# A two-layer recurrent block on one core: expert choice made per batch, token lists fetched by one gather, half stacks, respaced first-part events

## The chip, the cores and the metric

One core of a Trainium2 chip runs one program. The metric is the device time of one execution in microseconds (us), the median of several runs.

## The reference

Input: 8 batches of 512 tokens with 128 features. Two layers stand one behind the other, each `x = x + s * silu(f)`:

```python
xn = layernorm(x)
s  = linear_attention(xn)   # 16 heads, feature dim 16, (q.k)**2 instead of softmax, value dim 8, causal
f  = swiglu_ffn(xn)         # hidden 384, weights are integers / 127
x  = x + s * silu(f)
xn = layernorm(x)
s  = softmax_attention(xn)  # 16 query heads, 4 key heads, head dim 8, rope, causal, low-rank projections
f  = moe_ffn(xn)            # rms norm; softmax over 8 experts, the best one alone; 128 -> 512 -> 128, times its score
x  = x + s * silu(f)
```

## The kernel before

The work is a list of turns of 40 steps. A function per engine walks the same turns and steps and issues its own instructions, with semaphores between the engines. The **first part** (turns -1 to 8) does layer 1: turn t holds the scores of batch t, and parts of batches t-1, t+1 and t+2. The **second part** runs 9 turns behind it: its turn -2 lies in turn 7 and its turn -1 in turn 8 of the first part, and its turns 0 to 7 hold the exponentials (L1197) of batches 0 to 7 and the row maxima (L1573) of the batch after.

In the first part `first_events` says at which step of a turn TensorE makes each small product (`XN_AT, QK_AT, GATE_AT, UP_AT, ...`). All of these products pass through one ring of two PSUM banks (`misc`) in the order of `MISC_USES`; `take` makes TensorE wait until the use two places back has been read. So a product that follows too soon waits for a ScalarE or VectorE reading: the up product (L809) for `gated` (L1298), the query and key products (L796) for `rest_of` (L1280).

The scores of the first part are exact bf16 products: queries and keys are split in three parts (ScalarE L1107, VectorE L1280, GpSimd L1734 and L1737 in `parts23`), and `stack1` (L612, SP queue) copies them into 96-row stacks, 16 rows and 8 heads for each DMA (128 KB): 12 DMAs for each half of the heads (g = 0 for step 20 of the turn before, g = 1 for step 0). `scores1` (L755) waits for all 12 at its steps 0 and 20. For batch 0 the 6 key copies are issued from ScalarE (`stack_first_keys`, L1114). In the second part `stack` (L676) does the same with 24 smaller DMAs of 64 and 16 KB for a batch.

The expert choice waits for the end of the first part. In turn -1 and 0 of the second part VectorE computes, for all 4096 tokens at once, logits, best expert, a prefix sum over 32 blocks and the row of each token in an expert-sorted table (`route_scales` to `route_score`, lines 1470 to 1547). Then 32 steps (13 to 39 every second one, and 0 to 17 of turn 1) each normalise 128 tokens (L1637, L1638) and GpSimd scatters the rows to DRAM (`sort`, L1864). From step 21 of turn 1 the SP queue fetches the weights and the sorted rows of each of 39 tiles (`fetch_tile`, L694 to L696), 128 tokens of one expert. A tile is turned (L1029), multiplied by W1 (L1036), passed through silu, multiplied by W2 (L1044), and scattered to its tokens (L1870). `tile_step` spreads the 39 tiles over steps 66 to 310 counted from turn 0. When all of it is done, a tail loads the expert outputs of 8 batches (L729), and goes over ScalarE (`tanh_y`, L1249), VectorE (`combine`, L1707 and L1711), GpSimd (`add`, L1912) and the output DMA (L732), batch by batch.

```python
            def take(kind, b, k):
                n = MISC_AT[kind, b, k]
                if n >= MISC_BANKS:
                    wait_read(pe, *MISC_USES[n - MISC_BANKS])
                return misc_bank_of(kind, b, k)

def tile_step(k):
    return FIRST_TILE + k * (LAST_TILE - FIRST_TILE) // (TILES - 1)
```

## Time and profile before

| | |
|---|---|
| median of 3 runs | 931.84 us (931.79 to 932.18) |
| profiled execution | 933.6 us, of it the span of the instructions 931.8 us |
| TensorE matmul busy | 762.5 us, 82% of the span |
| VectorE / ScalarE / GpSimd busy | 556.9 / 467.5 / 426.9 us |
| mean granted TensorE clock | 0.914 of 2.4 GHz |
| expert tiles | 39 |

The profile shows for each instruction its engine, its source line, its duration, and what ended the idle time of the engine before it. L755 is line 755 of the kernel before. A group `out<-in` names the buffers. PE is TensorE, DVE VectorE, ACT ScalarE, POOL GpSimd; SPq, ACTq and POOLq are the queues from which DMAs are issued.

### The profile page before, as it was taken

The page shows a single profiled execution, that of the slowest core. Times are in us where ns is not written, and L with a number is a line of the kernel's source. Part 1 is how long each engine was busy: PE and PEld are TensorE (multiplying, and loading weights), DVE is VectorE, ACT ScalarE, POOL GpSimd, SP SyncE. Part 2 cuts the span into 40 slices and gives each one's busy share as a digit, 9 for nine tenths or more (in the row PEclk, how much of TensorE's full clock was granted, in tenths as well). Part 3 has the DMA queues.
Part 4 walks back from the last instruction along what each step waited for, and adds up shares of the span by engine and source line. Part 5 has one row for each costly group of instructions (what it writes and reads, how often), then busy time and mean ns, then how long its engine had stood idle before and what let it go on. Part 6 is the DMA issues. An engine that isn't in the chain of part 4 may idle for free.

```text
span 931.8 us, 15977 instructions
## 1 busy us (share of the span) xinstructions
PE 762.5 (82%) x5531; PEld 385.9 (41%) x5531; DVE 556.9 (60%) x1335; ACT 467.5 (50%) x912; POOL 426.9 (46%) x601
## 2 busy tenths in 40 slices
PE   3488898999999998788768858989898989888860
PEld 1224343434343443344333425555555555454430
DVE  4234636353535343367879847778887876775326
ACT  1366666666666655511344434555545544554651
POOL 4454444444444344435456843544545353423325
PEclk9689999999999999895778879999999988999975
DMA  3996955555555555326022153252534324222133
GB/s 80 123 156 74 183 69 69 69 69 69 69 68 68 68 70 68 43 99 152 4 40 51 36 131 103 66 119 75 106 124 96 104 69 100 93 96 93 65 91 90
DMA packets 78256, 79.69 MB, mean 86 GB/s; under 512 B 9511, under 2 KB 70929, under 8 KB 78176
## 3 DMA queue, kind: packets, MB, share of 16 engines
q1 hardware_dynamic: 75040, 73.66, 42.2%
q0 software_dynamic: 2272, 4.22, 1.6%
q10 hardware_dynamic: 864, 0.79, 0.8%
q8 instruction: 45, 0.74, 0.4%
q14 instruction: 35, 0.29, 0.1%
HBM read 13.37 MB, written 9.34 MB: 24 GB/s over the span
## 4 chain that ended last, share of the span: by engine, by line
PE 52%; DVE 15%; issue 11%; POOL 9%; ACT 8%; SPq 3%; DMA 1%; ACTq 0%; POOLq 0%; DVEq 0%
PE av_er L771 8%; PE ring_mr_pv L990 6%; PE ring_mr_pv L755 6%; DVE ffn_stack L1573 4%; PE misc L1044 4%; PE misc L1036 4%; PE av_er L971 3%; PE misc L809 3%; PE misc L796 3%; PE ring_mr_pv L949 3%; PE misc L817 2%; PE ring_mr_pv L945 2%; ACT squares_experts L1093 2%; DVE parts_rows L1612 2%; SPq L676 2%
## 5 line engine op out<-in xcount | busy, mean ns | idle before, releaser
L1093 ACT ACTIVATE squares_experts<-ring_mr_pv 128x512 f32<-128x512 f32 x320 | 186.4, 602 | 150.3 <-PE ring_mr_pv L755 147.2
L1197 ACT ACTIVATE q_stack_probs<-av_er 128x512 f32<-128x512 f32 x320 | 174.7, 592 | 90.1 <-PE av_er L971 88.9
L1573 DVE TENSOR_REDUCE ffn_stack<-ring_mr_pv 128x1 f32<-128x512 f32 (+3 forms) x352 | 206.7, 633 | 18.8 <-PE ring_mr_pv L949 16.7
L1748 POOL TENSOR_SCALAR_AFFINE_SELECT squares_experts<-squares_experts 128x640 f32<-128x640 f32 (+2 forms) x192 | 86.6, 483 | 194.0 <-ACT squares_experts L1093 194.0
L755 PE MATMUL ring_mr_pv<-q_stack_probs,k_stack_tiles 96*128 96x512 bf16 (+3 forms) x512 | 118.7, 308 | 11.6 <-DMA q_stack_probs<-parts_rows 11.6
L945 PE MATMUL ring_mr_pv<-mask,ident_b 64*128 64x128 bf16 (+2 forms) x704 | 111.2, 259 | 9.6 <-DVE ffn_stack L1573 8.1
L1845 POOL TENSOR_SCALAR_AFFINE_SELECT q_stack_probs<-q_stack_probs 128x512 f32<-128x512 f32 x128 | 82.7, 672 | 66.2 <-ACT q_stack_probs L1197 65.7
L771 PE MATMUL av_er<-squares_experts,v_ones_stack 128*32 128x512 f32 (+3 forms) x1024 | 98.8, 459 | 6.1 <-POOL squares_experts L1748 6.1
L1870 POOL DMA_INDIRECT expert_out<-sg_tile_out,squares_experts x39 | 39.4, 1011 | 134.4 <-DVE sg_tile_out L1628 132.7
L755 PEld LDWEIGHTS ring_mr_pv<-q_stack_probs,k_stack_tiles 96*128 96x128 bf16 x512 | 42.1, 100 | 118.0 <-ACT squares_experts L1093 52.8
L809 PE MATMUL misc<-xnT_tanh,ffn_stack 128*128 128x512 f32 x96 | 52.3, 626 | 15.7 <-DVE ffn_stack L1298 13.8
L1214 ACT ACTIVATE xnT_tanh<-parts_rows 128x512 f32<-128x512 f32 x39 | 24.6, 630 | 70.3 <-DVE parts_rows L1612 70.3
L1280 DVE TENSOR_TENSOR prep_project<-misc,parts_rows 128x512 f32<-128x512 f32 x32 | 22.0, 689 | 55.4 <-ACT parts_rows L1107 55.4
L1321 DVE COPY av_sb<-av_er 128x512 f32<-128x512 f32 x32 | 21.9, 683 | 54.7 <-PE av_er L771 54.1
L971 PE MATMUL av_er<-prep_project 50*128 50x512 bf16 x120 | 46.9, 408 | 8.5 <-ACT q_stack_probs L1197 4.6
L945 PEld LDWEIGHTS ring_mr_pv<-mask,ident_b 64*128 64x128 bf16 x704 | 42.3, 98 | 27.5 <-DVE ffn_stack L1573 19.0
L1044 PE MATMUL misc<-k_stack_tiles 128*128 128x128 f32 x312 | 47.0, 297 | 5.6 <-DVE ffn_stack L1581 2.5
L971 PE MATMUL av_er<-ffn_stack 50*128 50x512 bf16 x120 | 41.5, 397 | 11.9 <-ACT q_stack_probs L1197 9.4
L1298 DVE SCALAR_TENSOR_TENSOR ffn_stack<-ffn_stack,misc 128x512 f32<-128x512 f32 x24 | 16.5, 687 | 55.9 <-ACT ffn_stack L1121 55.9
L796 PE MATMUL misc<-xnT_tanh,prep_project 128*128 128x512 f32 x64 | 38.5, 692 | 11.2 <-DVE prep_project L1280 7.1
L1044 PEld LDWEIGHTS misc<-k_stack_tiles 128*128 128x128 f32 x312 | 41.7, 207 | 14.4 <-issue 8.7
L1036 PE MATMUL misc<-squares_experts,k_stack_tiles 128*128 128x128 f32 x312 | 45.4, 290 | 0.5 <-DVE ffn_stack L1581 0.5
(209 smaller groups left out, 1389.4 us busy)
## 6 DMA issues: line engine op xcount, KB each, us to landing
k_stack_tiles<-squares_experts SPq DMA_DIRECT2D x39, 578.0 KB, 3.3
q_stack_probs<-parts_rows SPq DMA_DIRECT2D x96, 128.0 KB, 4.6
k_stack_tiles<-parts_rows SPq DMA_DIRECT2D x90, 128.0 KB, 6.8
sorted_rows<-nobody SPq DMA_DIRECT2D x1, 2515.5 KB, 21.2
squares_experts<-sorted_rows SPq DMA_DIRECT2D x39, 64.5 KB, 3.1
prep_project<-prep_project SPq DMA_DIRECT2D x36, 64.0 KB
ffn_stack<-prep_project SPq DMA_DIRECT2D x36, 64.0 KB
x_all<-L_attn_hidden_states SPq DMA_DIRECT2D x8, 256.0 KB, 9.4
```

The costliest lines, as they stand in the source:

```text
L755: last = pe.matmul(ring[:, n % RING, col:col + w], k_stack1[0:PARTS * FD, h, P * j:P * j + P], q_stack1[0:PARTS * FD, h, P * j:T], start=T ...
L771: last = pe.matmul(av[32 * hh:32 * hh + 32, c % 2, P * j:T], v_ones1[:, j, 4 * c + hh, :], squares[:, c % 2, slot, col:col + T - P * j], s ...
L809: pe.matmul(bank, gate_up_T[:, (NC if kind == "up" else 0) + u], xnT[:, b % 2], start=True, stop=True)\
L945: pe.matmul(bank[:, :, keys - P:keys], ident_b[row:row + 64, half], mask[row:row + 64, half, None, :].to_broadcast([64, heads, P]), start= ...
L971: pe.matmul(er[:, n % ER].rearrange("p (h q) -> p h q", h=KH), k_stack[b % SBUFS][rows, g % 2, P * j:P * j + P], q_stack[b % SBUFS][rows, ...
L1036: last = pe.matmul(bank[:, P * c:P * c + P], w_tile[:, k % TRING, P * c:P * c + P], tileT[:], start=(c == 0), stop=True, skip_group_check= ...
L1044: last = pe.matmul(bank[:, 0:D], hid[:, c], w_tile[:, k % TRING, FE + D * c:FE + D * c + D], start=(c == 0), stop=(c == EC - 1))
L1093: nc.scalar.activation(squares[:, c % 2, slot], ring[:, n % RING], ACT.Square)\
L1197: nc.scalar.activation(probs[:, u % 2, group_at(n)].rearrange("p h q -> p (h q)"), er[:, n % ER], ACT.Exp, scale=EXP_SCALE).then_inc(exp_d ...
L1573: nc.vector.tensor_reduce(maxima[:, i, h0:h0 + heads], mr[:, (MB * b + n) % MR, 0:heads * keys].rearrange("p (h k) -> p h k", h=heads), AX ...
L1748: g.affine_select(out=view, in_=view, compare_op=ALU.is_ge, fill=0.0, base=0, pattern=pattern, channel_multiplier=-1).then_inc(masked1.sem, 1)
L1845: g.affine_select(out=view, in_=view, compare_op=ALU.is_ge, fill=0.0, base=0, pattern=[[0, KH], [1, P]], channel_multiplier=-1).then_inc(m ...
```

## The change

1. **Half stacks.** `stack1` issues every copy as two of 64 KB, one for 4 heads: 24 DMAs where there were 12. For batch 0 the first four heads go first, and `scores1` waits for them alone (`first_in`).
2. **Events of the first part respaced:** other steps for the products, `gated` two steps after its product instead of one.
3. **Choice per batch.** In the first part, batch t-1 gets its rms (5 small GpSimd operations), its normalised rows (written to DRAM by one DMA, SP step 28) and its logits; batch t-2 its best expert, its rank within the expert (`rank_tokens`: two small products more in the `misc` ring) and its place, and GpSimd scatters token numbers (4 bytes) instead of rows: 4 indirect DMAs in steps 28 to 36. The choice of the last batch is made in steps 0 to 14 of turn 0 of the second part.
4. **Lists by one gather.** In turn 0 one indirect DMA (step 20) fetches all 39 token lists, TensorE turns them (step 25), and each tile's rows are gathered by GpSimd 12 steps before the tile. SP fetches the weights alone, 9 steps after a tile's step.
5. **Tiles earlier:** steps 42 to 276 instead of 66 to 310. In turn 7 the expert outputs are loaded, and tanh, product, sum and output of batches 0 to 6 are done there, step by step; behind it only batch 7 is left, whose gate is multiplied in advance (`ready_last`, `finish_last`).

```diff
-XN_AT, QK_AT, GATE_AT, UP_AT, DOWN_AT = 0, (2, 4, 19, 22), (10, 24, 30), (12, 26, 32), 37
-V1_AT, OT1_AT, S1_AT, XN2_AT, LG_AT = 9, 14, 16, 29, 34
-PART1_AT, REST_AT, PARTS23_AT = (3, 5, 20, 23), (4, 6, 21, 24), (5, 7, 22, 25)
+XN_AT, QK_AT, GATE_AT, UP_AT, DOWN_AT = 0, (2, 4, 19, 23), (8, 24, 28), (13, 26, 33), 36
+V1_AT, OT1_AT, S1_AT, XN2_AT, LG_AT = 6, 15, 17, 29, 35
+PART1_AT, REST_AT, PARTS23_AT = (3, 5, 20, 24), (4, 6, 21, 25), (5, 7, 22, 26)
+FINISH_AT, STATS2_AT, RSTD2_AT, RMS_AT, NORM2_AT, ROWS_AT = 18, 19, 20, 21, 25, 27
+LOGIT_STEPS, EXP_AT, CUM_AT = (36, 37, 38, 39), 1, 2
+CHOICE_STEPS, RANK_AT, PLACE_AT = (0, 1, 20, 21, 22, 23, 24, 25), 18, (28, 31, 33, 36)
+LAST_CHOICE_STEPS, LAST_RANK_AT, LAST_PLACE_AT = (0, 1, 8, 9, 10, 11, 12, 13), 7, (11, 12, 13, 14)
...
-FIRST_TILE, LAST_TILE = STEPS + 26, STEPS * B - 10
+FIRST_TILE, LAST_TILE = STEPS + 2, STEPS * (B - 1) - 4
+TABLE_AT, LISTS_AT, FLOAT_AT, TURN_LISTS_AT, FETCH_FROM = 14, 20, 23, 25, 30
+GATHER, TX, TH, TM, TY, WEIGHTS = -12, 0, 2, 4, 6, 9
...
-                    for r, part in enumerate(order):
-                        sp.dma_start(dst[FD * r:FD * r + FD, GH * g:GH * g + GH, :], parts[:, i, part, g, :])\
-                            .then_inc(stack1_in[g].sem, 16)
+                    for half in range(2):
+                        for r, part in enumerate(order):
+                            sp.dma_start(dst[FD * r:FD * r + FD, GH * g + 4 * half:GH * g + 4 * half + 4, :],
+                                         parts[64 * half:64 * half + 64, i, part, g, :]).then_inc(stack1_in[g].sem, 16)
...
+            def write_rows(b):
+                wait_for(sp, rows_done, b, NB - 1)
+                sp.dma_start(rows.rearrange("(b n p) d -> b p n d", n=NB, p=P)[b], row_out).then_inc(rows_written, 16)
...
+                if slot == 0 and c < 2 and b == 0:
+                    pe.wait_ge(first_in[c], STACK_IN // 2)
+                elif slot == 0 and c % 2 == 0:
+                    stacked(pe, b, c // 2)
...
+            def rank_tokens(b):
+                bank = take("rk", b, 0)
+                wait_for(pe, cum_step, b, NB - 1)
...
+                pe.matmul(bank[:, 0:NB * E], before[:], onehot[:, NB * b:NB * b + NB].rearrange("p n e -> p (n e)"),
+                          start=True, stop=False, skip_group_check=True)
+                last = pe.matmul(bank[:, 0:NB * E], ones[:], cum[:, b % 2].rearrange("p n e -> p (n e)"), start=False,
+                                 stop=True, skip_group_check=True)
...
+            def place(n):
+                wait_for(pool, choice, n // NB, PLACED_OP)
...
+                g.indirect_dma_start(token_list, bass.IndirectOffsetOnAxis(ap=pos[:, n:n + 1], axis=0),
+                                     token[:, n:n + 1], None).then_inc(listed, 16)
...
+            def gather_lists():
+                pool.wait_ge(table, TABLE_ROWS)
+                pool.wait_ge(listed, 16 * B * NB)
+                g.indirect_dma_start(list_rows, None, token_list.rearrange("(n p) a -> n (p a)", p=P),
+                                     bass.IndirectOffsetOnAxis(ap=my_row[0:TILES], axis=0)).then_inc(lists_in, 16)
...
+            def float_lists():
+                dve.wait_ge(lists_in, 16)
+                nc.vector.tensor_copy(list_f, list_rows).then_inc(lists_float, 1)
...
+            def gather_tile(k):
...
+                g.indirect_dma_start(tile_in[:, k % IN_RING], None, rows,
+                                     bass.IndirectOffsetOnAxis(ap=tile_tok[:, k:k + 1], axis=0),
+                                     bounds_check=B * T - 1, oob_is_err=False).then_inc(tile_in_done[k % IN_RING], 16)
...
+                if t == B - 1:
+                    for m in range(B * NB):
+                        if y_tanh_step(m) == step:
+                            tanh_y(*divmod(m, NB))
...
+            def finish_last():
+                b, half = B - 1, NB // 2
+                bank = misc_wait(dve, "s", b, 0).rearrange("p (n d) -> p n d", n=NB)
+                dve.wait_ge(last_ready, 3)
+                for part in range(2):
+                    rows_now = slice(half * part, half * (part + 1))
+                    nc.vector.tensor_tensor(y_tanh[:, b, rows_now], bank[:, rows_now], y_tanh[:, b, rows_now], ALU.mult)\
+                        .then_inc(last_ready, 1)
+                    dve.wait_ge(last_ready, 4 + part)
+                    nc.vector.tensor_tensor(x_all[:, b, rows_now], x_all[:, b, rows_now], y_tanh[:, b, rows_now], ALU.add)\
+                        .then_inc(last_done, 1)
```

## Rows read from the trace of the kernel before

**Rows 1.** Windows, squares (L1093) alone: us, busy (x), TensorE clock, DMA share, GB/s.
```profile
36.50:81.50 45.00, 22.94 (x40) 0.84 0.81 113
...
217.00:261.60 44.60, 23.46 (x42) 1.00 0.61 72
...
350.70:402.00 51.30, 22.55 (x41) 0.93 0.40 50
```

**Rows 2.** Windows, all engines: us, PE, PEld, DVE, ACT, POOL busy (x), clock.
```profile
217.00:261.60 44.60, 40.41 (x290) 18.83 (x288) 21.05 (x68) 28.69 (x54) 20.47 (x36) 1.00 0.61 72
402.50:443.70 41.20, 35.01 (x225) 17.76 (x222) 33.99 (x84) 3.26 (x8) 19.27 (x18) 0.70 0.51 143
443.70:504.40 60.70, 45.87 (x301) 19.53 (x301) 51.19 (x126) 24.71 (x48) 31.97 (x41) 0.75 0.16 31
...
851.50:894.70 43.20, 36.96 (x239) 18.76 (x239) 15.12 (x31) 26.38 (x53) 14.76 (x20) 0.96 0.16 54
```

**Rows 3.** Waits of TensorE in turn 4, 217.0 to 261.6: us, times, longest.
```profile
PE misc L809 <- DVE ffn_stack L1298: 1.8, 2, 0.9
PE misc L796 <- DVE prep_project L1280: 1.0, 1, 1.0
PE misc L780 <- DVE gate_route L1313: 0.4, 1, 0.4
```

**Rows 4.** Windows, exponentials (L1197) alone, columns as in rows 1.
```profile
443.70:504.40 60.70, 22.18 (x40) 0.75 0.16 31
504.40:568.60 64.20, 22.12 (x40) 0.84 0.26 69
...
627.60:680.00 52.40, 21.59 (x40) 1.00 0.35 90
...
734.00:797.90 63.90, 21.85 (x40) 0.89 0.33 95
...
851.50:894.70 43.20, 21.67 (x40) 0.96 0.16 54
```

**Rows 5.** The chain that ended last, in order of time: start us, us, what.
```profile
442.91 1.99 DMA ffn_stack<-prep_project
...
903.61 2.06 PE misc L1012 x8
```

**Rows 6.** Timeline of GpSimd, its last instruction: start us, us, idle before.
```profile
924.46 1.26 POOL L1912 TENSOR_TENSOR x_all<-q_stack_probs,x_all 128x512 f32<-128x512 f32 x1 [0.63 <-DVE q_stack_probs L1711]
```

**Rows 7.** Timeline of the SP queue: start us, us, line, number of issues.
```profile
19.76 4.34 SPq L612 DMA_DIRECT2D q_stack_probs<-parts_rows  x6
...
29.77 3.87 SPq L612 DMA_DIRECT2D q_stack_probs<-parts_rows  x6
...
42.68 9.92 SPq L587 DMA_DIRECT2D x_all<-L_attn_hidden_states  x5
...
373.37 16.62 SPq L676 DMA_DIRECT2D prep_project<-prep_project  x24
```

**Rows 8.** Timelines of ScalarE's queue and of GpSimd in the start.
```profile
19.76 3.94 ACTq L1114 DMA_DIRECT2D k_stack_tiles<-parts_rows  x6
...
28.59 1.15 POOL L1737 TENSOR_TENSOR parts_rows<-prep_project,parts_rows 128x512 bf16<-128x512 f32 x1
```

**Rows 9.** Groups by line: busy us, mean ns of one, idle before.
```profile
L1036 PE MATMUL misc<-squares_experts,k_stack_tiles 128*128 128x128 f32 x312 | 45.4, 290 | 0.5 <-DVE ffn_stack L1581 0.5
...
L1249 ACT ACTIVATE q_stack_probs<-prep_project,gate_route 128x128 f32<-128x128 f32 x16 | 4.8, 391 | 0.0
```

**Rows 10.** Windows, buffer gate_route alone: us, DVE, ACT, POOL busy (x), clock, DMA.
```profile
443.70:504.40 60.70, 15.00 (x51) 0.00 (x0) 12.24 (x13) 0.75 0.16 31
504.40:568.60 64.20, 10.61 (x38) 0.00 (x0) 20.29 (x21) 0.84 0.26 69
```

**Rows 11.** Windows, buffer k_stack_tiles alone: us, PE, PEld, DVE, ACT busy (x), clock.
```profile
443.70:504.40 60.70, 2.07 (x4) 1.17 (x4) 10.35 (x24) 0.41 (x1) 0.75 0.16 31
```

**Rows 12.** Timeline of GpSimd, turn 0 of the second part: start us, us.
```profile
481.19 1.14 POOL L1838 TENSOR_TENSOR prep_project<-prep_project 32x512 bf16<-32x512 f32 x1
```

More of the change, by code:

```diff
@@ L124, in first_events @@
                 if step == at]
+    if batch(t - 2) and step == (RANK_AT if t - 2 < B - 1 else LAST_RANK_AT):
+        out.append(("rk", t - 2, 0))
     return out
@@ L190, in tiles_at, with y_tanh_step, gates_at @@
     return [k for k in range(TILES) if tile_step(k) + after == t * STEPS + step]
-def sorts(t, step):
-    early = range(13, STEPS, 2)
-    if t == 0 and step in early:
-        return [early.index(step)]
-    n = len(early) + step
-    return [n] if t == 1 and n < B * NB else []
+def y_tanh_step(m):
+    return Y_TANH_AT + m * (STEPS - 1 - Y_TANH_AT) // (B * NB - 1)
+def gates_at(step, after):
+    return [b for b in range(B) if y_tanh_step(NB * b + NB - 1) + after == step]
 def weighed(t, step):
@@ L224, in second_events @@
             out.append(("m", t + 1, i))
-    if t == 0 and step == 2:
-        out.append(("cnt", 0, 0))
+    if t == 0 and step == TURN_LISTS_AT:
+        out.append(("lt", 0, 0))
     if step == O_LAST_AT and batch(t - 1):
@@ L484, in program @@
         stack1_in = [count(f"stack1_in{g}", STACK_IN) for g in range(2)]
+        first_in = [sem(f"first_in{half}") for half in range(2)]
         scores1_done = count("scores1_done", STEPS)
@@ L546, in program @@
         tile_done = count("tile_done", 1)
-        y_in = [sem(f"y_in{b}") for b in range(B)]
         y_tanh_done = count("y_tanh_done", NB)
@@ L657, in first_step @@
                     stack1(t + 1, 0, (0, 1))
-                if t == 1 and step == 10:
+                if t == 0 and step == 10:
                     fill()
+                if batch(t - 1) and step == ROWS_AT + 1:
+                    write_rows(t - 1)
                 if t == B and step == 9:
@@ L1148, in first_step @@
                     square(t, step)
+                if batch(t - 2) and step == EXP_AT:
+                    exp_logits(t - 2)
                 if batch(t + 1):
@@ L1548, in expert_biases @@
+                    if step in LOGIT_STEPS:
+                        choose(t - 1, LOGIT_STEPS.index(step))
+                at = CHOICE_STEPS if t - 2 < B - 1 else LAST_CHOICE_STEPS
+                if batch(t - 2) and step in at:
+                    choose(t - 2, len(LOGIT_STEPS) + at.index(step))
             def expert_biases():
@@ L1891, in second_step @@
                         split(t + 2, k)
-                if step == SCALE_S_AT and batch(t - 1):
+                if step == SCALE_S_AT and batch(t - 1) and t < B:
                     scale_s(t - 1)
```

595 lines of the change are left out of this document (332 added, 263 removed).

## The prediction

> **What bounds the kernel now.** I cut the span into turns of 40 steps by the squares and the exponentials, read the engines of each turn, then TensorE's waits and the chain that ended last.
>
> The first part: a middle turn takes 44.6 us [rows 1], and TensorE is busy for 40.4 of it at the full granted clock, while VectorE and GpSimd are idle for half of it [rows 2]. So it is TensorE's order plus its waits: 1.8 us for the gate, 1.0 for the split keys, 0.4 for the down product's gate [rows 3]. Turn 7 has 51.3 [rows 1].
>
> The second part is uneven. Turns 0 and 1 take 60.7 and 64.2 us [rows 4]; turn 0 is VectorE's, 51.2 of 60.7 busy, with a granted clock of 0.75, so TensorE spends half of it or so on the lower of its two levels, 1.2 GHz [rows 2]. Turns 2 to 6 last from 568.6 to 851.5, 282.9 us, a mean of 56.6 between 52.4 and 63.9; turn 7 takes 43.2 [rows 4].
>
> The tail: TensorE's last product ends at 905.7 [rows 5], GpSimd's last sum at 925.7 [rows 6], the span at 931.8. These 26.1 us are a row of eight batches through VectorE and GpSimd, with TensorE idle.
>
> The profiled execution took 933.6 us: the span and 1.8 around it. I sum against 933.6 and take the 1.8 off at the end, since the median is 931.84. A difference of 0.2% is about what a measurement can tell from none.
>
> **The change, part by part.**
>
> *Start, with the half stacks.* ScalarE issued 6 key copies from 19.76 to 23.70, SP its 6 in 4.34 us [rows 7, 8], and the first square came at 36.5 [rows 1]. With half the bytes the first scores can start earlier: between 0 and 8 us (half of 16.7), say 6. But the queues pay for it. ScalarE now issues 12, 3.9 us more, and its next casts, hence GpSimd's last split (end 29.74 [rows 8]), come 3.9 later: SP starts the second half of batch 0 at 33.7, not 29.77 [rows 7]. That is 24 issues at 0.645 (3.87 for 6 [rows 7]), 15.5 us, to 49.2; behind it stand ten small loads (29.77 + 2 x 3.87 = 37.5 to 42.68: 5.2 us) and five inputs, 3.2 us at that rate or 9.9 as seen [rows 7]: 57.6 to 64.3. Only then come batch 1's first 24 copies, 15.5 us, with 2.0 to the last landing [rows 5] and 1 to the first square: 76 to 83, where before turn 1 began at 81.5 [rows 1]. I take 80: **-1.5** (-5.5 to +1.3). The early start is lost on SP's queue.
>
> In later turns 24 issues cost 16.6 us (24 of the similar `stack` copies [rows 7]) and 2.0 to land: 18.6 of a half turn of 22.3. They are hidden, with 2 to 3 us to spare.
>
> The Trainium skill, in "DMA: Bandwidth & Descriptors", section "Rules for kernel authors", speaks against this edit: merge small transfers, those under 64 KB being mostly overhead, and don't split one over two partition halves, since the halves share the same engines. By it the early start would be worth nothing and this term +1.3; no row here shows halves.
>
> *Respaced events, turns 1 to 6.* The up product gets 5, 2 and 5 steps after its gate for 2, 2 and 2, and a bank's reading falls between; the last key product comes a step later, the down product a step earlier. That removes 1.8 + 1.0 + 0.4 = 3.2 us a turn [rows 3]. Added on TensorE are two rank products in each turn from the third on: 0.29 each for a product of four times the columns [rows 9] (156 in 45.4 us, two records each), so 0.2 to 0.6 in all, I take 0.5. They also shift the ring: the turned outputs of step 21 now wait for VectorE's reading of the rank, behind its sums and statistics of steps 18 and 19. That wait is not in the trace; between 0 and 1.0 (the longest of rows 3), I take 0.5. VectorE gets some 4 us a turn more and GpSimd 7 (4 scatters, 9 small operations): hidden in their idle halves [rows 2]. GpSimd's scatters are placed away from its masks; without that cover the attention products would wait some 0.97 each (20.29 for 21 [rows 10]). Six turns at -2.2: **-13.2** (0 to -19.2).
>
> *Turns 7 and 8.* Turn 7 keeps its second-part inserts, -1.5 (+1 to -3). In turn 8 VectorE is busy 34.0 of 41.2 [rows 2], and gets the choices of two batches and the rows; SP gets one DMA more before the stacks of batch 1, whose landing ended this turn [rows 5]: +1 (0 to +3). Together **-0.5**.
>
> *Turn 0 of the second part.* The whole-batch choice and its row sorting leave VectorE: 15.0 and 10.35 us on its two buffers, about 4.5 named in both [rows 10, 11], so 21 of 51.2. In come 8 choice, 16 table and 2 list operations of some 0.2 (51 on the old buffer took 0.29 each [rows 10], these are narrower): 5.5. VectorE then has 36 us; TensorE's 45.9 at a clock of 0.75 [rows 2] is the next bound. And a new wait: the lists are gathered when all token numbers have landed, and the last scatter stands in GpSimd behind the split of batch 2, which ended at 481.2 before, 37 us into the turn [rows 12], held up by late steps; at 1.1 us a step it would end at about step 21, the lists land some 6 steps later, and VectorE and TensorE stand at steps 23 and 25 waiting: 3 to 5 us, with what is queued behind them, maxima and exponentials. I take 50 for 60.7: **-10.7** (-3 to -16).
>
> *Turn 1* loses 10.6 us of VectorE and 20.3 of GpSimd [rows 10] and gets 6.7 tiles for 2.5. I price it as a mean tile turn, 56.6, plus 0.7: **-6.9**. *Turns 2 to 6* get 6.7 tiles where they had 6.4 (39 over 234 steps, not 244); a tile's two products take 2.3 us (twice 45.4 / 39 [rows 9]): 0.7 a turn, **+3.5**. The tile gathers add 6.5 us to GpSimd, which is not the bound. The spread between 52.4 and 63.9 is how tiles fall against the ring's other uses, and the phases are all new: for turns 1 to 6 together -25 to +44.
>
> *Turn 7* has no tiles, but 32 tanh of 0.39 [rows 9], 12.5 us, on ScalarE with 26.4 busy [rows 2], and seven batches of products and sums. TensorE falls to some 20 busy of 43 and may drop to its lower level. **+2** (-4 to +8).
>
> *Tail.* After the last product there are four VectorE operations of half width: 0.3 to 0.63 each (half the 1.26 of the sum in rows 6), 1.8 in all; then 6.1 from the last sum to the end, as before. 7.9 for 26.1: **-18.2** (-16 to -19). Batch 7's advance work sits in VectorE before the last copy of sums and is hidden behind GpSimd's masks, or costs 1 to 2.
>
> Sum: -1.5 - 13.2 - 0.5 - 10.7 - 6.9 + 3.5 + 2 - 18.2 = -45.5. 933.6 - 45.5 - 1.8 = **886**.
>
> **Rivals.** *The ring's waits only move* (0.16). Two banks in another order; VectorE's load at steps 23 to 29 (normalising, second norm, rows) delays the gates as before. The 13.2 are lost: 899.
>
> *Good phases* (0.12): every tile turn like the best, 52.4 and 0.7: six are 25 less, 861. *Bad phases* (0.06): all like the worst, 63.9 and 0.7: 44 more, 930. For each stands that such turns are in rows 4, against it that the five were mixed.
>
> *Turn 7 becomes ScalarE's* (0.06): each exponential pair waits behind tanh with TensorE on its lower level: 10 more, 896.
>
> *SP's stacks take the place of the waits, and it is slower than before* (0.05). A stack takes 24 issues, 2 to land and 1 to start, and a half turn of the forecast 21.2: waits at steps 0 and 20 begin at 0.76 us an issue, and the change loses all of its 45.5 over some 13 half turns at 0.90. At 0.95 the price is 4.6 x 13 = 60: 946. For it: 0.72 an issue with both queues at work (4.34 for 6 [rows 7]). Against it: 0.65 and 0.69 in the other rows 7. The rule named above, "Rules for kernel authors" in the Trainium skill's "DMA: Bandwidth & Descriptors", is of this kind.
>
> **How the numbers follow.** The forecast has 0.55. The range 862 to 908 holds it with most of its unknown bounds, the moved waits (899) and turn 7 (896), and leaves out the extremes of the phases and the slow stacks. Faster by over 0.2% are all but the slow stacks and part of the bad phases: 0.93; within 0.2%: 0.02; slower: 0.05.
>
> **What would show it.** Squares: first at about 30, turn 1 at about 80 with TensorE waiting at its start for a stack DMA; turns 2 to 6 at 42 to 43 us, no wait of the up product (L809) for the gate, a new short one of the turned outputs (L780) for VectorE's rank reading. Turn 0 of the second part at 50 with VectorE waiting some 4 us for the list gather; turns 1 to 6 with a mean of 57; 8 us from TensorE's last product to the end. I am wrong if first-part turns stay at 44 or more, if TensorE waits for stacks in every half turn, or if tile turns leave 53 to 64.

## The result and the profile after

The changed kernel takes 961.12 us (median of 4 runs, 952.73 to 965.72) where the kernel before took 932.01 beside it: a ratio of 1.0297, 95% interval 1.0263 to 1.0331. It is slower by 3%; the forecast was 886, faster by 5%. The profiled execution took 962.35 us with a span of 960.6. Ratios and their intervals, here and below, are of undisturbed runs alone; the medians of two experiments, the plain DMA and the whole stacks done properly, include three and two runs of ten that were longer, and would be 1.0 and 1.1 us lower without them.

I cut both traces by the first square or exponential of each turn (the last cut is the start of the last exponential). The sum of the differences is the 28.8 us by which the spans differ.

| stretch | before | after | difference | term of the prediction |
|---|---|---|---|---|
| start of turn 1 | 81.5 | 75.4 | -6.1 | -1.5 |
| first part, turns 1 to 6 | 269.3 | 297.2 | +27.9 | -13.2 |
| turns 7 and 8 | 93.0 | 93.4 | +0.4 | -0.5 |
| second part, turn 0 | 60.6 | 64.0 | +3.4 | -10.7 |
| turn 1 | 64.3 | 60.6 | -3.7 | -6.9 |
| turns 2 to 6 | 282.9 | 313.5 | +30.6 | +3.5 |
| turn 7, to the last exponential | 42.4 | 40.7 | -1.7 | +2 |
| from there to the end | 37.8 | 15.8 | -22.0 | -18.2 |

The two ends of the kernel came out better than forecast. The loss stands in the six middle turns of the first part and the tile turns of the second. The windows over all engines of the kernel after (us from the span's start; length; PE, PEld, DVE, ACT and POOL busy with their counts; granted clock, DMA share, GB/s), for turn 4 of the first part and turns 0, 3 and 7 of the second:

```profile
221.20:272.70 51.50, 42.93 (x294) 20.81 (x293) 23.99 (x81) 28.39 (x54) 27.04 (x49) 0.93 0.21 65
...
466.00:530.00 64.00, 43.53 (x304) 18.18 (x305) 42.48 (x89) 24.73 (x49) 28.38 (x39) 0.77 0.19 37
...
653.40:720.20 66.80, 57.10 (x431) 32.59 (x430) 46.91 (x85) 29.92 (x62) 33.89 (x39) 0.87 0.26 81
...
904.10:944.80 40.70, 31.89 (x154) 9.92 (x154) 18.48 (x30) 29.01 (x72) 19.57 (x22) 0.79 0.33 92
```

Turn 4 of the first part answers to the first line of [rows 2]: 51.5 us for 44.6, TensorE's clock 0.93 for 1.00, and GpSimd 27.0 busy for 20.5. No engine is busy all the time, so waits have a share in the turn. TensorE's waits over the whole span (us, times, longest):

```profile
PE ring_mr_pv L811 <- DMA k_stack_tiles<-parts_rows: 20.0, 4, 7.1
PE ring_mr_pv L1062 <- POOL q_stack_probs L1982: 19.5, 11, 3.1
...
PE ring_mr_pv L1017 <- DMA ffn_stack<-prep_project: 6.3, 1, 6.3
PE misc L1091 <- DVE gate_route L1530: 5.8, 1, 5.8
```

In turn 4 the waits of [rows 3] for the gate (L809 before) and the split keys (L796 before) are gone, and over the whole span four others stand in front. The scores (L811) wait for their stack at the start of turns 1, 4, 5 and 6 (2.9, 5.3, 4.7 and 7.1). The weighting of the second part (L1062) waits for GpSimd's masks, 19.5 us where the same wait was 12.6 in the kernel before:

```profile
PE ring_mr_pv L990 <- POOL q_stack_probs L1845: 12.6, 7, 5.6
```

The second part's turn 0 waits 6.3 for its stack and 5.8 for the token lists.

The stack is the odd one. The SP queue issues the 24 copies for turn 5 at the rate of [rows 7], over by 260.8 (start us, us, line, number of issues):

```profile
244.15 7.55 SPq L642 DMA_DIRECT2D q_stack_probs<-parts_rows  x12
251.74 9.03 SPq L642 DMA_DIRECT2D k_stack_tiles<-parts_rows  x12
260.81 0.59 SPq L672 DMA_DIRECT2D rows<-sg_tile_out  x1
267.37 6.80 SPq L642 DMA_DIRECT2D q_stack_probs<-parts_rows  x7
```

The last of the stack's 1536 packets of 1 KB starts at 261.8; what moves until 263 is the row write (L672). From 263 on nothing moves but the fourth scatter, as the DMA engines show in 40 slices of 0.15 us (262 to 268: busy tenths, then GB/s):

```profile
DMA  9999990000000001200000000000000000000000
GB/s 287 287 287 294 290 195 14 0 0 0 0 0 0 0 3 7 10 3 0 0 0 0 0 0 0 0 0 0 0 0 0 0 0 0 0 0 0 0 0 0
```

And yet TensorE's scores start only at 272.0, when the last of the stack's semaphore increments arrives: 10.2 us after its last packet (10.6 and 12.1 in turns 3 and 5). What is new in this stretch are the row write on the SP queue and GpSimd's four scatters of 4-byte token numbers (the last increment of the fourth comes 15.2 us after its start):

```profile
254.90 1.17 POOL L1886 DMA_INDIRECT token_list<-token,pos  x1 [0.17 <-issue]
...
257.62 0.97 POOL L1886 DMA_INDIRECT token_list<-token,pos  x1 [0.17 <-issue]
258.90 0.96 POOL L1886 DMA_INDIRECT token_list<-token,pos  x1 [0.30 <-issue]
...
262.82 0.97 POOL L1886 DMA_INDIRECT token_list<-token,pos  x1 [0.17 <-DVE logits L1455]
```

In a tile turn the chain of work that ended last runs through GpSimd for 15 us on end. From turn 3 of the second part (start us, us, what):

```profile
683.85 1.17 POOL prep_project L1971
...
690.48 0.47 POOL squares_experts L2013
...
691.88 1.01 POOL expert_out L2024
...
692.92 1.05 POOL xn2T_all L1991
...
694.14 1.05 POOL squares_experts L2013
...
695.21 0.95 POOL q_stack_probs L1982
```

That is: the six operations of the split, a tile gather (L2013), a tile scatter (L2024), the scaling, a second gather, a mask (L1982), another scatter, three more masks; the last mask ends at 699.2 and TensorE's weighting follows it. The gathers are new on this engine.

At the end the kernel does what was forecast: TensorE's last eight products start at 954.6 and end at 956.7, four VectorE operations follow, and the span ends at 960.6.

```profile
954.59 2.06 PE misc L1084 x8
...
957.93 0.43 DVE x_all L1744
```

### The profile page after: what moved, and what is told of

It reads as the page before. It is cut to its first block, busy times and chain, and to the rows that moved or that the text cites. A ratio compares the mean times of both kernels' runs of the same rounds, so it can differ in the third digit from the quotient of the medians.

```text
span 960.6 us, 16419 instructions
## 1 busy us (share of the span) xinstructions
PE 790.1 (82%) x5562; PEld 402.4 (42%) x5562; DVE 568.2 (59%) x1370; ACT 463.4 (48%) x919; POOL 480.7 (50%) x711
## 4 chain that ended last, share of the span: by engine, by line
PE 41%; POOL 14%; issue 10%; DVE 9%; ACT 4%; DMA 3%; SPq 3%; POOLq 0%; ACTq 0%; DVEq 0%
PE ring_mr_pv L1062 6%; PE av_er L827 4%; PE misc L1111 4%; PE av_er L1043 3%; PE ring_mr_pv L1021 3%; PE misc L1103 3%; PE misc L865 3%; DVE ffn_stack L1648 3%; PE ring_mr_pv L811 2%; PE ring_mr_pv L1017 2%; POOL q_stack_probs L1982 2%; POOL prep_project L1971 2%; POOL squares_experts L1841 2%; SPq L720 2%; POOL prep_project L1975 2%
## 5 line engine op out<-in xcount | busy, mean ns | idle before, releaser
L1648 DVE TENSOR_REDUCE ffn_stack<-ring_mr_pv 128x1 f32<-128x512 f32 (+3 forms) x352 | 206.9, 632 | 19.8 <-PE ring_mr_pv L1021 17.1
L811 PE MATMUL ring_mr_pv<-q_stack_probs,k_stack_tiles 96*128 96x512 bf16 (+3 forms) x512 | 113.5, 313 | 22.3 <-DMA k_stack_tiles<-parts_rows 20.0
L1982 POOL TENSOR_SCALAR_AFFINE_SELECT q_stack_probs<-q_stack_probs 128x512 f32<-128x512 f32 x128 | 85.2, 693 | 78.8 <-ACT q_stack_probs L1271 78.3
L1017 PE MATMUL ring_mr_pv<-mask,ident_b 64*128 64x128 bf16 (+2 forms) x704 | 112.8, 261 | 13.2 <-DVE ffn_stack L1648 6.7
L2024 POOL DMA_INDIRECT expert_out<-sg_tile_out,gate_route x39 | 39.4, 1010 | 115.7 <-DVE sg_tile_out L1703 113.4
L811 PEld LDWEIGHTS ring_mr_pv<-q_stack_probs,k_stack_tiles 96*128 96x128 bf16 x512 | 47.2, 103 | 106.9 <-issue 46.5
L1111 PE MATMUL misc<-k_stack_tiles 128*128 128x128 f32 x312 | 53.4, 325 | 10.0 <-DVE k_stack_tiles L1694 4.1
L1111 PEld LDWEIGHTS misc<-k_stack_tiles 128*128 128x128 f32 x312 | 47.4, 232 | 18.5 <-issue 8.9
L1043 PE MATMUL av_er<-ffn_stack 50*128 50x512 bf16 x120 | 44.0, 412 | 12.2 <-ACT q_stack_probs L1271 8.8
L1043 PE MATMUL av_er<-prep_project 50*128 50x512 bf16 x120 | 47.4, 413 | 7.9 <-ACT q_stack_probs L1271 4.1
L1348 DVE TENSOR_TENSOR prep_project<-misc,parts_rows 128x512 f32<-128x512 f32 x32 | 22.0, 688 | 51.6 <-ACT parts_rows L1174 51.5
L2013 POOL DMA_INDIRECT squares_experts<-rows,gate_route x39 | 41.0, 1051 | 12.8 <-issue 8.6
L1389 DVE COPY av_sb<-av_er 128x512 f32<-128x512 f32 x32 | 21.9, 684 | 43.0 <-PE av_er L827 36.6
L1062 PE MATMUL ring_mr_pv<-q_stack_probs,ffn_stack 128*32 128x512 f32 x240 | 38.2, 713 | 10.7 <-POOL q_stack_probs L1982 10.7
L1021 PE MATMUL ring_mr_pv<-prep_project 48*128 48x256 bf16 (+3 forms) x192 | 47.0, 342 | 0.0
```

The lines of the kernel that those rows point to most:

```text
L811: last = pe.matmul(ring[:, n % RING, col:col + w], k_stack1[0:PARTS * FD, h, P * j:P * j + P], q_stack1[0:PARTS * FD, h, P * j:T], start=T ...
L1017: pe.matmul(bank[:, :, keys - P:keys], ident_b[row:row + 64, half], mask[row:row + 64, half, None, :].to_broadcast([64, heads, P]), start= ...
L1043: pe.matmul(er[:, n % ER].rearrange("p (h q) -> p h q", h=KH), k_stack[b % SBUFS][rows, g % 2, P * j:P * j + P], q_stack[b % SBUFS][rows, ...
L1062: last = pe.matmul(pv[32 * g:32 * g + 32, :], v_ones[b % SBUFS][:, j, g, :], probs[:, u % 2, g].rearrange("p h q -> p (h q)"), start=(j == ...
L1111: last = pe.matmul(bank[:, 0:D], hid[:, c], w_tile[:, k % TRING, FE + D * c:FE + D * c + D], start=(c == 0), stop=(c == EC - 1))
L1648: nc.vector.tensor_reduce(maxima[:, i, h0:h0 + heads], mr[:, (MB * b + n) % MR, 0:heads * keys].rearrange("p (h k) -> p h k", h=heads), AX ...
```

## The experiments

Theory A: the 4-byte scatters hold back the landings of the copies beside them. Theory B: the tile gathers on GpSimd's queue push the masks back, TensorE waits, and its clock falls. Each has rivals, named in the expectations. All ratios are to the kernel before. What the expectations call tile turns 4 and 6 (clock 0.87, the chain of 15.4 us) are turns 3 and 5 in the count of this document.

**Whole stacks.** For the time alone: the features stand in an order that whole copies do not match, so the scores are of mixed features.

```diff
-                    for half in range(2):
-                        for r, part in enumerate(order):
-                            sp.dma_start(dst[FD * r:FD * r + FD, GH * g + 4 * half:GH * g + 4 * half + 4, :],
-                                         parts[64 * half:64 * half + 64, i, part, g, :]).then_inc(stack1_in[g].sem, 16)
+                    for r, part in enumerate(order):
+                        sp.dma_start(dst[FD * r:FD * r + FD, GH * g:GH * g + GH, :],
+                                     parts[:, i, part, g, :]).then_inc(stack1_in[g].sem, 16)
...
```

> The changed kernel, but with whole stacks again (12 DMAs of 128 KB a half turn) everywhere save the first scores of batch 0. In the changed kernel TensorE waits at the start of turns 4, 5 and 6 for the stack, 5.3, 4.7 and 7.1 us, though the last 1-KB packet of the stack has moved some 6 to 10 us before. Theory A (the 4-byte scatters of the token lists, which start some 11 us after the stack does, hold back the landings of the DMAs behind and beside them): a whole stack is issued in 8 us and has landed before the first scatter, so these waits go, turns 3 to 5 fall from 51.9, 51.5 and 53.8 us to 45 to 47, and the kernel takes 936 to 944. Rival R1 (24 issues are simply too many for SP, no scatter needed): the same here, the waits go. Rival R2 (something else at the turn's start, the row write or TensorE's own order): turns 3 to 5 stay at 50 or more and the time at 955 to 965.

Measured: 930.02 us (922.24 to 933.66), ratio 0.9961 (0.9927 to 0.9995), better than expected. Turns 3 to 5 take 45.3, 44.8 and 44.8 at a clock of 1.00, and no wait for a stack is left in them. This rules out R2 (the row write is still there), but not R1: half the issues and an earlier end come together here.

**No scatters, 24 copies kept.**

```diff
-            nc.vector.memset(nobody, NOBODY).then_inc(nobody_done, 1)
...
-                if step in at and batch(t - 2):
-                    place(NB * (t - 2) + at.index(step))
...
+            g.iota(nobody, [[1, LIST_TILES]], base=0, channel_multiplier=LIST_TILES).then_inc(nobody_done, 1)
```

> The changed kernel with its half stacks, without the 32 scatters of token numbers; the lists are filled once with consecutive numbers instead (left out: the sorting of tokens into lists, so tile k holds rows 128k to 128k+127 and the last 7 tiles none; the 39 gathers and scatters of tiles stay and move 4096 rows as before). Theory A (the 4-byte scatters hold back the landings of the stacks): the turn-start waits for the stack go although SP issues the same 24 copies; turns 3 to 5 take 45 to 47 us instead of 51.9, 51.5 and 53.8, and turn 0 of the second part loses its wait of 6.3 for the stack and of 5.8 for the lists and takes 50 to 57 instead of 64; the kernel takes 922 to 938. R1 (24 issues are too many by themselves): turns 3 to 5 stay at 51 to 54 and only turn 0 gains its list wait, 953 to 960.

Measured: 919.47 us (914.02 to 924.0), ratio 0.9864 (0.981 to 0.9919), below the range expected. Turns 3 to 5 of the first part and turn 0 of the second by the windows, then the stack's issues in turn 4 of the first:

```profile
169.30:214.10 44.80, 40.36 (x294) 19.64 (x293) 23.89 (x82) 28.05 (x54) 23.04 (x45) 1.00 0.23 78
214.10:258.90 44.80, 40.36 (x294) 19.65 (x292) 23.91 (x82) 28.06 (x54) 23.05 (x45) 1.00 0.23 77
258.90:303.80 44.90, 40.46 (x295) 19.74 (x293) 24.13 (x82) 28.16 (x55) 23.08 (x45) 1.00 0.23 78
...
440.60:489.80 49.20, 40.19 (x303) 17.25 (x304) 40.85 (x89) 24.21 (x48) 24.45 (x35) 0.84 0.22 45
```

```profile
235.22 7.55 SPq L642 DMA_DIRECT2D q_stack_probs<-parts_rows  x12
242.81 8.52 SPq L642 DMA_DIRECT2D k_stack_tiles<-parts_rows  x12
```

The 24 issues are all there, and so is the row write behind them; the stack has landed 0.8 us after its last packet started instead of 10.2. R1 falls. Turn 0 of the second part takes 49.2, its stack wait is 1.8, and no wait for the lists is left. The scatters cost 961 - 919 = 42 us, the dearest thing in the change. A first form of this run, with the lists left empty, gave no time; one thing expected of it fails here: TensorE's wait for the masks in a first-part turn, 1.5 in the changed kernel, was to lose at least 1 us and is 1.6. So the scatters in GpSimd's queue do not make that wait.

**Scatters of 512 bytes.** Is it the scatter, or its 4 bytes? The same 32 scatters, at the same steps and places, with rows of 512 bytes to a table of their own; the lists are filled as in the last one.

```diff
-                g.indirect_dma_start(token_list, bass.IndirectOffsetOnAxis(ap=pos[:, n:n + 1], axis=0),
-                                     token[:, n:n + 1], None).then_inc(listed, 16)
+                g.indirect_dma_start(wide, bass.IndirectOffsetOnAxis(ap=pos[:, n:n + 1], axis=0),
+                                     ident[:], None).then_inc(listed, 16)
```

> The changed kernel with its half stacks and with the 32 scatters at their steps and indices, but each writes 128 rows of 512 bytes instead of 128 numbers of 4 bytes, to a table of its own; the lists are filled with consecutive numbers (left out: the sorting of tokens). Theory A4 (it is the 4-byte writes to memory that hold back the landings): like the kernel without scatters, first turns 3 to 5 at 44.8 to 46 us, turn 0 of the second part under 56, the kernel 917 to 930. Rival A (any scatter from GpSimd beside 24 stack copies does it, whatever its rows): turns 3 to 5 at 50 to 54, TensorE's wait for the stack at the turn's start 4 to 8 us, the kernel 945 to 962.

Measured: 923.76 us (922.12 to 927.75), ratio 0.9908 (0.988 to 0.9937). Turn 3, the window and the longest wait of TensorE in it:

```profile
170.60:215.50 44.90, 40.48 (x295) 19.76 (x293) 24.02 (x82) 28.17 (x55) 27.05 (x49) 1.00 0.25 83
```

```profile
PE av_er L828 <- POOL squares_experts L1841: 1.5, 1, 1.5
```

GpSimd is as busy as in the changed kernel (27.05 in 49 instructions), and 128 times the bytes are written, yet the stacks of turns 3 to 5 land 0.7 to 1.0 us after their last packet. So neither the number of scatters nor their place does it, but how they write: 4 bytes at a time. One thing changed along with the size: a row of 512 bytes has its stretch of memory to itself, while the numbers of neighbouring places in a list lie 4 bytes apart. No run has 4-byte numbers far apart, so size and closeness are not told apart. Turn 0 missed its bound, 59.4 for "under 56": its list gather still waits for the last of the scatters, now of 64 KB.

**Tile rows by a plain DMA.** The lists' order is left out, as the expectation says.

```diff
+            def direct_tile(k):
...
+                at = P * (k % (B * NB))
+                sp.dma_start(tile_in[:, k % IN_RING], rows[at:at + P]).then_inc(tile_in_done[k % IN_RING], 16)
...
+                for k in tiles_at(t, step, GATHER):
+                    direct_tile(k)
...
-                for k in tiles_at(t, step, GATHER):
-                    gather_tile(k)
```

> The changed kernel with each tile's input fetched by one plain DMA of 128 consecutive rows on SP's queue at the same step, in place of GpSimd's gather by the token list (left out: the sorting of rows into tiles, so the tiles hold other tokens). Theory B (the 39 gathers of 1.05 us on GpSimd's queue stand ahead of the masks and splits, TensorE waits, and its clock falls): turns 1 to 6 of the second part, 374 us together, fall to 340 to 352, the mean waits of TensorE for GpSimd's masks from 2.8 a turn to under 1, and the granted clock of turns 4 and 6 rises from 0.87 to 0.95 or more; the kernel takes 928 to 940. Rival C (the phases of the tiles against the ring's other uses, and 7 tiles in a turn, set it; the gathers are beside it): turns 1 to 6 stay at 366 to 378 together and the time within 5 us of 961.

Measured: 924.53 us (917.61 to 932.22), ratio 0.9903 (0.9867 to 0.9939). Turns 1 to 6 take 342.3 us together, 32 less. Turn 3, the same work as turn 3 of the kernel after (431 products), and the waits for masks over the whole span:

```profile
640.00:696.30 56.30, 50.67 (x431) 29.21 (x430) 44.66 (x85) 29.71 (x61) 26.74 (x32) 1.00 0.32 99
```

```profile
PE ring_mr_pv L1074 <- POOL q_stack_probs L1994: 7.1, 6, 2.8
```

56.3 us for 66.8: the clock is 1.00 for 0.87, TensorE's busy time 50.7 for 57.1, and the mask waits fall from 19.5 to 7.1. Of the 10.5 us, 6.4 are the same products at a higher clock and 4.1 are idle time. Rival C falls, and theory B holds as far as this run goes, which takes the gathers off GpSimd altogether; the next one leaves them there.

**Gathers and scatters clear of the split.**

```diff
+def clear_of_split(step, to):
+    r = step % STEPS
+    return step - r + to if 12 <= r <= 20 else step
+def gathers_at(t, step):
+    return [k for k in range(TILES) if clear_of_split(tile_step(k) + GATHER, 11) == t * STEPS + step]
+def sends_at(t, step):
+    return [k for k in range(TILES) if clear_of_split(tile_step(k) + TY, 21) == t * STEPS + step]
...
```

> The changed kernel with those tile gathers that fall on steps 12 to 20 of a turn moved ahead to step 11 and those tile scatters that fall there moved back to step 21, so that GpSimd's splits of the keys and queries, the scaling and the masks behind them run without them. Theory B: the long chain through GpSimd in each tile turn (15.4 us from the first split to the last mask in turn 4) shortens by the 2 gathers and up to 2 scatters in it, 2 to 4 us, the wait of 3.1 for the masks falls under 1, and turns 1 to 6 together fall from 374 to 350 to 364. Rival C: turns stay within 1 us each, 370 to 378 together. A third way: the scatters moved back delay the next tile's copies, and waits of TensorE for VectorE's tile copies grow by what is won.

Measured: 940.12 us (931.79 to 944.51), ratio 1.0087 (1.0057 to 1.0117). Turns 1 to 6 take 351.8, and the waits for masks fall to 7.7 in all, as low as with the plain DMA, although every gather and scatter is still on GpSimd:

```profile
PE ring_mr_pv L1078 <- POOL q_stack_probs L1998: 7.7, 11, 1.8
```

So what counts for these waits is the place in the queue, not GpSimd's load. In turns 1 to 6, 10 us more than with the plain DMA are left; TensorE's waits for a tile's hidden values (L1710) are one part, 4.3 in all where the plain DMA has 1.7. They were 4.1 in the changed kernel, so the third way of the expectation did not come about.

**Neither scatters nor gathers.** The lists filled with consecutive numbers and the plain DMA for the tiles, both edits as above.

> The changed kernel without either of the two suspected costs: the lists are filled with consecutive numbers (no scatters of token numbers) and each tile's rows are fetched by one plain DMA on SP's queue (left out: the sorting of tokens into lists and tiles). If scatters and gathers are the two whole causes of the miss, their prices add: 919.5 - 32 = 887 (883 to 895), which is about the 886 forecast; first turns 3 to 5 at 44.8, turn 0 of the second part at 49 to 51, turns 1 to 6 at 340 to 348 together. If a third cause is left, or the two overlap, the time stays over 900.

Measured: 891.41 us (889.72 to 894.45), ratio 0.957 (0.9532 to 0.9608). This is inside the range expected, though turn 0 took 52.4 for 49 to 51. The two prices add up nearly: 69.7 us together, 41.7 and 36.6 one by one. By stretch this kernel differs from the one before by -4.1 (start of turn 1), +0.3 (first turns 1 to 6), -0.3 (7 and 8), -8.2 (second turn 0), -9.1 (1), +3.7 (2 to 6), -3.6 (7) and -22.6 (end): -43.9 for the forecast's -45.5. That the sum comes so close is luck in part, and it hides a third miss: the respacing brings nothing where 13.2 were forecast, and the start, turn 1, turn 7 and the end are 14.8 better together than their terms.

**Whole stacks done properly.** A second copy of the first query and key weights keeps the order for the half copies of batch 0; everything is computed.

```diff
+        wqk_first = sb("wqk_first", [D, 2, P])
...
+                weights = wqk_first[:, i] if b == 0 and g == 0 else wqk[:, i, g]
...
```

> The changed kernel with whole stacks everywhere save the first scores of batch 0, for which a second copy of the first query and key weights keeps the order that the half copies need (two small VectorE operations more at the start). Both theories of the first part: like the whole stacks above, first turns 3 to 5 at 44.8 to 45.3 us, 927 to 934 us, ratio to the kernel before 0.993 to 1.000. If the extra copy of weights costs at the start, the first square comes later than 28.2 and the time rises by as much, under 1 us.

Measured: 931.57 us (923.94 to 939.45), ratio 0.9956 (0.9928 to 0.9984): as expected in time, with turn 3 at 44.8, though turns 4 and 5 took 47.0 and 46.8 in the profiled run (clock 0.96, no wait for a stack; the cause is open). It serves as the base for the next.

**The old spacing on it.** The steps of the turned outputs, the sums and the down product, and the two steps for `gated`, stay as in the changed kernel.

```diff
-XN_AT, QK_AT, GATE_AT, UP_AT, DOWN_AT = 0, (2, 4, 19, 23), (8, 24, 28), (13, 26, 33), 36
-V1_AT, OT1_AT, S1_AT, XN2_AT, LG_AT = 6, 15, 17, 29, 35
-PART1_AT, REST_AT, PARTS23_AT = (3, 5, 20, 24), (4, 6, 21, 25), (5, 7, 22, 26)
+XN_AT, QK_AT, GATE_AT, UP_AT, DOWN_AT = 0, (2, 4, 19, 22), (10, 24, 30), (12, 26, 32), 36
+V1_AT, OT1_AT, S1_AT, XN2_AT, LG_AT = 9, 15, 17, 29, 35
+PART1_AT, REST_AT, PARTS23_AT = (3, 5, 20, 23), (4, 6, 21, 24), (5, 7, 22, 25)
```

> The kernel with whole stacks and the second copy of the first weights (931.6, first turns 3 and 6 at 44.8 and 44.1 us), with the gate, up, key and value products of the first part back at the steps of the kernel before (gates 10, 24, 30; ups 12, 26, 32; last key 22; values 9). The forecast's term for the respacing: it removes 1.8 us for the gate and 1.0 for the split keys in each turn, so with the old steps turns 2 to 6 take 46.9 to 47.6 us and the kernel 10 to 15 more, 941 to 947. Rival (the waits of the bank ring only change their names): turns stay at 44.1 to 45.5 and the time within 5 of 931.6.

Measured: 931.84 us (922.74 to 934.33), ratio 0.9991 (0.9958 to 1.0024). Turns 3 to 5 take 44.8, 44.8 and 44.9, the same as the new spacing takes at its best; turn 1 is 2.1 longer than in the base and turn 6 is 0.7 longer. TensorE's waits in turn 4 with the old spacing, and then in turn 3 with the new one:

```profile
PE misc L836 <- DVE av_sb L1390: 1.3, 1, 1.3
PE misc L866 <- DVE ffn_stack L1367: 0.9, 1, 0.9
PE misc L836 <- DVE spread L1475: 0.7, 1, 0.7
```

```profile
PE av_er L827 <- POOL squares_experts L1846: 1.4, 1, 1.4
PE misc L836 <- DVE ffn_stack L1367: 1.1, 1, 1.1
PE misc L836 <- DVE spread L1475: 0.7, 1, 0.7
```

The waits change their names: 2.2 for the outputs' copy and the gate become 2.5 for the masks and the gate. The rival was right.

**Putting the mends together.** First whole stacks and the clear split:

> The whole stacks and the tile gathers and scatters kept clear of the splits, together. If the two losses are separate, as theories A and B have it, the gains add: 930 less 21 is 909 (905 to 914), first turns 3 to 5 at 45, second turns 1 to 6 at 352 together. If the second part's gain was in truth recovered from the first part's state (its clock), less than 10 comes on top: 918 to 930.

Measured: 912.9 us (911.12 to 917.54), ratio 0.9806 (0.9765 to 0.9847), with turns 1 to 6 at 354.1: the gains add (first turn 4 took 47.0 where 45 was expected). Then the last scatters moved, those of batch 7 ahead of the split in GpSimd's queue:

```diff
...
+                if t - 2 == B - 1 and step in (2, LAST_PLACE_AT[0]):
+                    for i in range(NB):
+                        place(NB * (B - 2 if step == 2 else B - 1) + i)
```

> As before it, and the last two batches' scatters of token numbers moved: those of batch 6 from the end of turn 8 to step 2 of the second part's turn 0, those of batch 7 all to step 11, ahead of the splits in GpSimd's queue. Theory A: the stack of turn 0 lands 2 to 3 us after its issue instead of 6.0, so TensorE's wait of 6.3 there falls to 1 to 3; the lists are complete some 8 us earlier, so its wait of 5.8 for them goes; turn 0 falls from 63.9 to 53 to 57 and the kernel to 899 to 904. Rival D (turn 0 is VectorE's or the masks', the waits only change their names): turn 0 stays over 60 and the time within 3 of the kernel without this edit.

Measured: 906.5 us (904.23 to 909.97), ratio 0.972 (0.9691 to 0.9749). It gains 6.4 over the kernel without this edit, where 9 to 14 would have met the expectation: the wait for the stack is gone, the one for the lists is still 3.4, and turn 0 takes 60.0, so rival D has part of it. Then the masks ahead of the gather in a step, and the gathers three steps later:

```diff
-GATHER, TX, TH, TM, TY, WEIGHTS = -12, 0, 2, 4, 6, 9
+GATHER, TX, TH, TM, TY, WEIGHTS = -9, 0, 2, 4, 6, 9
...
+                (i, j), h = UNITS[step // KH], step % KH
+                if batch(t) and i == j:
+                    zero_behind(t, i, h)
...
```

> The best kernel so far (906.5), with GpSimd's masks put ahead of the tile gather within a step, and the gathers 9 steps ahead of their tile instead of 12, so that they no longer fall on the steps of the tile scatters. Theory B (every microsecond of GpSimd ahead of a mask is TensorE's): turns 1 to 6 of the second part, 357 us together there, fall to 342 to 352 and the time to 893 to 902. Rival C (what is left in those turns is VectorE's tile copies of 1.7 and the clock): they stay at 352 to 360 together and the time at 902 to 910.

Measured: 902.75 us (900.18 to 907.41), ratio 0.9671 (0.9632 to 0.9711); turns 1 to 6 take 351.3 where they took 357.0, inside theory B's range by the turns and just inside C's by the time. The median is 3.8 lower than before this edit, but the times of the two kernels overlap, so what speaks for a gain are the turns of one profiled run each, and it is smaller than B had it. Last, list entries of 64 bytes:

```diff
-        token_list = nc.dram_tensor("token_list", (LIST_TILES * P, 1), I32, kind="Internal").ap()
+        token_list = nc.dram_tensor("token_list", (LIST_TILES * P, LW), I32, kind="Internal").ap()
...
-                                     token[:, n:n + 1], None).then_inc(listed, 16)
+                                     token[:, n:n + LW], None).then_inc(listed, 16)
...
```

> The best kernel so far (902.8: whole stacks, tile gathers and scatters clear of the splits, masks first, last scatters moved), with each entry of the token lists 64 bytes wide instead of 4 (the first word counts), and everything computed. Theory A4 (4-byte writes hold back the landings): the 44.8 us of first turns 4 and 5 come back from 47.5 and 47.4, the wait for the lists and for the stack in turn 0 of the second part shrinks and turn 0 falls from 56.8 to 50 to 54; the kernel takes 889 to 898. Rival A64 (an entry of 64 bytes is still too short, only long rows are free): turns 4 and 5 stay at 47 or more and the time at 899 to 907.

Measured: 898.54 us (896.32 to 901.67), ratio 0.9632 (0.9607 to 0.9656), everything computed: the best of those that compute everything, 3.7% faster than the kernel before, and just above the range expected. It is 4.2 less than without this edit, but the intervals of the two ratios overlap, so this gain by itself is not clear of noise. What the entries of 64 bytes do is plain in the landings: the fourth scatter of a batch lands 2.1 us after it starts in first turns 3 to 5, where it took 9.4 to 14.1 with 4 bytes. First turns 4 and 5 are at 44.8, but they do not decide between the theories: with 4 bytes they took 47.5 and 47.4 in the run before this one, and 44.8 and 45.0 in the one before that, whose first part is the same. Turn 0 of the second part is 56.0, not 50 to 54 (56.8 without the edit); its wait for the lists is 1.2 where it was 2.5, and VectorE's maxima (3.5) and the masks (2.9) are among what TensorE waits for most.

## Why the prediction was wrong

Two of its own signs of being wrong were there: first-part turns of 44 or more, and tile turns above 64 (66.8 and 66.6).

*"They are hidden, with 2 to 3 us to spare" (the half stacks).* This step failed. The terms in it were right: 24 issues take 16.6 us in turn 4 and land 0.8 us after the last packet when no 4-byte scatter is beside them. What the step left out is the part of the change that stands in the same window. I had priced the four scatters by GpSimd's time alone ("hidden in their idle halves") and never as transfers. They begin 10.8 us after the stack does, and behind them a landing took 10 to 12 us. Turns 3 to 5 lost 22.8 us against 44.8, 17.1 of it waiting for the next stack; most of the rest goes with the clock, 0.91 to 0.95 there where it is 1.00 without these waits. Why 4-byte writes hold up the landing of other copies stays open.

My rival for a slower kernel had the place right (a TensorE waiting for SP's stacks at the turn's start) and the cause wrong: an issue costs 0.63 to 0.83, not 0.90 or more throughout, and with 0.63 to 0.74 and no scatters the waits are not there. So its sign came true, and with 946 for 961 nearly its size, for another reason than its own. The rule that I set beside it, from "Rules for kernel authors" in the Trainium skill's "DMA: Bandwidth & Descriptors", that halves of a transfer serialize and that under 64 KB one pays mostly overhead, did not decide either. With halves (of 64 KB each) and with whole copies turns 3 to 5 take 44.8, and the early start that was to be worth nothing by it came: the first square is at 27.4, not 36.5 [rows 1], though no run takes the first half copies alone away.

*"Six turns at -2.2" (the respaced events).* Failed as the rival "the ring waits only move" had it. The waits of [rows 3] went as forecast, and others of the same length came: 1.5 for the masks, 1.1 of the turned outputs (L836) for the gate's reading, 0.7 for the rank (forecast 0.5). Without scatters and gathers the six turns stand at +0.3, not -13.2. One part of that was visible in advance: I had taken the waits away one by one without asking which reader then comes last in the same ring.

*Turn 0, "I take 50".* Right in its load: without scatters it takes 49.2 and with neither cost 52.4. Wrong in the changed kernel for the same reason as above: the lists' wait was 5.8 for a forecast 3 to 5, and the stack, which I had not listed here, landed 6.0 us after its issue and kept TensorE 6.3 us.

*"The tile gathers add 6.5 us to GpSimd, which is not the bound".* This is the second failed step, 32 us. The busy time was about right (39 gathers of 1.05 us, GpSimd 33.9 of 66.8 busy in turn 3), and GpSimd is indeed not full. But its queue is in order, and two gathers stand between the split and the masks that TensorE is waiting for. By the rule that I had used for the first part, a moved instruction must be followed in its queue, this was to be seen: [rows 12] showed the split of batch 2 at 481.2, late and with everything behind it. With the gathers gone, turns 2 to 6 stand at +3.7 for the forecast +3.5.

*Start, turn 7, tail.* -6.1 for -1.5, -1.7 for +2, -22.0 for -18.2: each came out better, the start and the tail by more than their bounds allowed. The queue sum for the start had 3.2 to 9.9 us for five inputs, and they took 3.4. In the tail the four VectorE operations took 1.7 as forecast (1.8), and the 6.1 from the last sum to the end, taken over from the kernel before, measured 2.2. There the last sum is VectorE's and no longer GpSimd's; which part of the 6.1 hung on that no run isolates.

The prediction had bounded each part by rows of the kernel before. It failed where two new parts met: scatters beside stacks, gathers ahead of masks.

## What to carry to other kernels

Price a new DMA twice: its time on the queue that issues it, and what it does to transfers already in flight; scattered writes of 4 bytes belong next to nothing that an engine waits for. Rows of 512 bytes in their place gave 37 of the 42 us back; entries of 64 bytes, tried only beside whole stacks, landed as soon. An instruction moved to an engine that is half idle can still cost its full length if it stands in that queue between a late producer and the work that the critical engine waits for: list the queue's order over a turn, not its busy share. And a wait taken out of a two-bank ring is worth what the next wait behind it leaves.

## What was not expected of the hardware

- 128 writes of 4 bytes by one indirect DMA, four times in 9 us, held back the completion of unrelated copies by some 10 us while the DMA engines' rows show next to no traffic. The scatters' own landing took 12.7 to 15.7 us after the start of the fourth in turns 3 to 5, and 2.1 and 2.2 with 64 and 512 bytes, whose entries also lie 64 and 512 bytes apart. The Trainium skill, "DMA: Bandwidth & Descriptors", section "Specifications", says that transfers under 512 bytes are done as read-modify-write; the runs agree that 4 bytes are dear here and show no such price at 64. Why completions of other copies are caught in it, no run here shows.
- The half copies kept the DMA engines busy for a share of 0.23 of a turn of 44.8 us, the whole ones for 0.54 to 0.66, for the same 1 KB packets in the same number; the turn's time was the same.
- Two turns with the same products can get different clocks. In the kernel with the last scatters moved, second turns 2 and 4 have the same 429 products:

```profile
552.80:610.20 57.40, 50.10 (x429) 29.15 (x428) 44.76 (x85) 29.49 (x61) 33.34 (x38) 1.00 0.32 91
...
671.40:734.70 63.30, 55.63 (x429) 33.70 (x428) 45.85 (x85) 29.81 (x63) 33.45 (x38) 0.89 0.35 98
```

  One ran at full clock and one at a mean of 0.89, and that is 5.9 us. Both follow a turn at 0.94, and TensorE's waits in them are much alike (1.7 in all for the exponentials is the most in each); the slower one has 1.4 us more of them in one place, the turning of a tile (L1113, 1.6 for 0.2). Whether that makes the difference no row here shows.
